# Attention in two parts of 12 and 4 groups, with the experts between them and their results joined by GpSimd during the last four

### What does this kernel compute?

```python
xn = (x - mean) / sqrt(var + 1e-5)                 # over the 256 features
qkv = xn @ w_qkv                                   # 16 heads of 16
attn = softmax(where(causal, q @ k.T / 16, -1e30))
a = (attn @ v).reshape(...) @ w_o
w, e = top_k(softmax(xn @ gate_w.T), 2)            # 2 of 8 experts, weights normalised
f = sum over the 2 of w * (silu(xn @ gate[e]) * (xn @ up[e])) @ down[e]
out = x + a + f
```

### What does the change do?

Attention is called twice, for groups 0 to 11 and 12 to 15, with `experts` between. `experts` projects the first 12 blocks of 512 tokens (6144 of the 8192 tokens) and stores them to `part_d` instead of keeping `acc`; two tiles `part` take turns, loaded with x and stored. During groups 12 to 15 GpSimd multiplies the experts' rows by their weights and adds them to the rows of `part_d` (for the last four blocks, to x). `project_last` projects the last 2048 tokens after attention. Sending rows and splitting weights move into groups 3 to 11, LayerNorm's root to GpSimd, and the first operands of attention are loaded before the last LayerNorm block's stores.

```diff
 # layernorm_qkv: GpSimd, behind the split of block n
+            def root(n):
+                wait_alone(pool, veps_done, n + 1, passed)
+                nc.gpsimd.tensor_tensor(inv[:, :], veps[:, :], minus_half[:, :], ALU.pow).then_inc(rooted, 1)
 # experts: SyncE
+            def load_x(m, b):
+                sp.dma_start(part[b][:, :, :], x_t[bass.ds(m, 1)].squeeze(0)).then_inc(block_loaded[b], 16)
+            def store_part(m, b):
+                sp.wait_ge(proj_added, FREE + JT * (m + 1))
+                sp.dma_start(part_t[bass.ds(m, 1)].squeeze(0), part[b][:, :, :]).then_inc(part_stored[b], 16)
             def step(n, r, k):
                 if not last_ones(n, XG):
                     sp.wait_ge(xT_done, n + 1)
                     sp.wait_ge(scattered[r % YR], 16 * HALVES * (XG // YR * k + r // YR + 1))
                     load_rows(n + XG, r)
-                if r % JT == JT - 1 and not below(n, GI) and not last_ones(n, GI):
+                more = projecting(n) and not (isinstance(n, int) and n >= PROJ_END - GI)
+                if r % JT == JT - 1 and more:
                     b = r // JT
                     sp.wait_ge(oT_done, n - GI + 1)
                     load_block(2 * k + b, b)
+                ended = not isinstance(n, int) or GI + JT <= n < PROJ_END + JT
+                if r % JT == 1 and ended:
+                    store_part(2 * k - 2 - (r == 1), r // JT ^ 1)
+                if r % JT == 2 and ended and not (isinstance(n, int) and n >= PROJ_END - GI + JT):
+                    b = r // JT ^ 1
+                    sp.wait_ge(part_stored[b], 16 * (k - (b == 1)))
+                    load_x(2 * k - (r == 2), b)
 # attention, closing part: GpSimd, per block m, spread by JOIN_STEPS
+                    for rank in range(2):
+                        ys = join.ys[q][rank]
+                        for j in range(JT):
+                            tile = m * JT + j
+                            nc.gpsimd.tensor_scalar(ys[:, j, :], ys[:, j, :], weights[:, rank, tile:tile + 1], None,
+                                                    ALU.mult).then_inc(weighed, 1)
...
+                        for half in range(2):
+                            cols = slice(half * JT // 2, (half + 1) * JT // 2)
+                            nc.gpsimd.tensor_tensor(base[:, cols, :], base[:, cols, :], ys[:, cols, :], ALU.add
 # project_last: per tile t of 16
+                nc.vector.tensor_tensor(oT[t % RING][:, :, :], o_in[b][:, :, cols], inv_in[b][:, :, cols], ALU.mult).then_inc(oT_done, 1)
...
+                for c in range(KC):
+                    last = nc.tensor.matmul(pP[t % RING][:, 0:D], oT[t % RING][:, c, :], w_o_sb[:, c, :],
+                                            start=c == 0, stop=c == KC - 1)
...
+                nc.vector.tensor_tensor(rows_of, pP[t % RING][:, 0:D], rows_of, ALU.add).then_inc(proj_added, 1)
 # program
+            attend(range(0, HELD), None)
+            experts(nc, rows, slot_d, tile_expert, ffn, y_d, ident_h, x, o_d, sums_d, inv_d, w_o_sb, part_d)
+            join = Join(nc, throughout, low, part_d, y_d, x, out)
+            attend(range(HELD, GROUPS), join)
+            project_last(nc, o_d, sums_d, inv_d, w_o_sb, join)
```

More of the change, by code:

```diff
@@ L188 @@
 assert LOW_TILES == (BATCH - 1) * BATCH_TILES
-assert all((i + 1) * CHUNK <= (g + 1) // HGS * BATCH_TILES * 2 * D for g, of in CHUNKS_AT.items() for i in of)
+assert all((i + 1) * CHUNK <= (g + 2) // HGS * BATCH_TILES * 2 * D for g, of in CHUNKS_AT.items() for i in of)
 class Values:
@@ L465, in step @@
                                         ALU.subtract).then_inc(xn_lo_done, 1)
+                if not is_block(n, NBLK - 1):
+                    root(n + 1)
             every_block(pool, step)
@@ L690, in load_qk_of, with __init__ @@
                               ).then_inc(loaded, 16)
-def attention(nc, ops, split_d, v_all, o_d, sums_d, slots, tokens, slot_d, clear, rows, xn_d, ends, tile_expert, space, weights, ident, w_largest, w_o, w_o_sb, gate_up, down, stage, ffn):
-    with ExitStack() as ctx:
+class AttentionState:
+    def __init__(self, nc, ctx):
         def sb(name, shape, dt=F32):
             return ctx.enter_context(nc.sbuf_tensor(name, shape, dt))
-        def ps(name, shape, dt=F32):
-            return ctx.enter_context(nc.psum_tensor(name, shape, dt))
@@ new lines, in __init__ @@
+        self.pe_passed = sem("pe_passed")
+        self.scores_done = sem("scores_done")
+        self.exp_done = sem("exp_done")
+        self.masked = sem("masked")
+        self.pv_done = sem("pv_done")
+        self.ring_written = sem("ring_written")
+        self.bank_read = [sem(f"bank_read{b}") for b in range(PM_RING)]
+        self.shift_max = sem("shift_max")
+        self.shift_step = sem("shift_step")
+        self.shift_loaded = [sem(f"shift_loaded{c}") for c in range(NCH)]
+        self.o_copied = sem("o_copied")
@@ new lines, in __init__ @@
+        self.o_stored = [sem(f"o_stored{u}") for u in range(2)]
+class RouteWork:
+    def __init__(self, sb, sem):
+        self.j_int = sb("j_int", [1, SLOT_TILES, EXPERTS], I32)
+        self.j_f = sb("j_f", [1, SLOT_TILES, EXPERTS])
+        self.j_e = sb("j_e", [1, SLOT_TILES])
+        NT = TOK // P
+        full = [P, NT, EXPERTS]
+        self.z = sb("z", full)
+        self.ez = sb("ez", full)
+        self.prb = sb("prb", full)
+        self.eq = sb("eq", full)
+        self.cand = sb("cand", full)
+        self.hot = [sb(f"hot{r}", full) for r in range(2)]
+        self.sel = sb("sel", full)
+        self.quarter = sb("quarter", [P, NT, EXPERTS // 2])
+        self.pair = sb("pair", [P, NT, EXPERTS // 4])
+        self.mx = sb("mx", [P, NT])
+        self.total = sb("total", [P, NT])
+        self.inv = sb("inv_total", [P, NT])
+        self.best = [sb(f"best{r}", [P, NT]) for r in range(2)]
+        self.first = sb("first", [P, NT])
+        self.tk = [sb(f"tk{r}", [P, NT]) for r in range(2)]
+        self.counts = sb("counts", [P, 2, CH])
+        self.cum = self.z[:, :, :].rearrange("p t e -> p (t e)").rearrange("p (e t) -> p e t", t=NT)
+        self.pos = self.ez
+        self.tiles_i = sb("tiles_i", [P, EXPERTS], I32)
+        self.tiles_i2 = sb("tiles_i2", [P, EXPERTS], I32)
+        self.tiles_f = sb("tiles_f", [P, EXPERTS])
+        self.begins = sb("begins", [P, EXPERTS])
+        self.largest = sb("ffn_largest", [P, 2])
+        self.largest_w = sb("ffn_largest_w", [2, 1])
+        self.power_w = sb("ffn_power_w", [2, 1], I32)
+        self.power_diag = sb("ffn_power_diag", [2, 2])
+        self.power = sb("ffn_power", [P, 2])
+        self.inv_power = sb("ffn_inv_power", [P, 2])
+        self.square = sb("square", [P, 1])
+        self.before_tile = self.counts[:, 0, :].rearrange("p (t e) -> p t e", e=EXPERTS)
+        self.in_tile = self.counts[:, 1, :].rearrange("p (t e) -> p t e", e=EXPERTS)
+        self.w_step = sem("w_step")
+        self.largestT_done = sem("largestT_done")
+        self.power_spread = sem("power_spread")
+        self.route_step = sem("route_step")
+        self.z_done = sem("z_done")
+        self.ez_done = sem("ez_done")
+        self.total_done = sem("total_done")
+        self.inverted = sem("inverted")
+        self.max_done = sem("max_done")
+        self.prb_done = sem("prb_done")
+        self.eq_done = sem("eq_done")
+        self.cand_done = sem("cand_done")
+        self.first_done = sem("first_done")
+        self.hot_done = sem("hot_done")
+        self.sel_done = sem("sel_done")
+        self.counted = sem("counted")
+        self.count_chain = sem("count_chain")
+        self.begins_done = sem("begins_done")
+        self.chain = sem("chain")
+        self.j_made = sem("j_made")
@@ new lines, with __init__, base @@
+class Join:
+    def __init__(self, nc, ctx, low, part_d, y_d, x, out):
+        self.last = ctx.enter_context(nc.sbuf_tensor("last_rows", [P, TOK // P - HELD_BLOCKS * JT, D], F32))
+        self.part_t = part_d.rearrange("(n j p) d -> n p j d", j=JT, p=P)
+        self.y_t = y_d.rearrange("(r n j p) d -> r n p j d", r=2, j=JT, p=P)
+        self.x_t = x.rearrange("b (n j p) d -> (b n) p j d", j=JT, p=P)
+        self.out_t = out.rearrange("b (n j p) d -> (b n) p j d", j=JT, p=P)
+        at = [[low[:, (3 * q + i) * JT:(3 * q + i + 1) * JT, :] for i in range(3)] for q in range(JOIN_RING)]
+        self.bases = [of[0] for of in at]
+        self.ys = [of[1:] for of in at]
+    def base(self, m):
+        if m < HELD_BLOCKS:
+            return self.bases[m % JOIN_RING]
+        return self.last[:, (m - HELD_BLOCKS) * JT:(m - HELD_BLOCKS + 1) * JT, :]
@@ new lines, in attention, with sb, ps, sem @@
+def attention(nc, groups, state, join, ops, split_d, v_all, o_d, sums_d, slots, tokens, slot_d, clear, rows, xn_d, ends, tile_expert, space, weights, ident, w_largest, w_o, w_o_sb, gate_up, down, stage, ffn):
+    with ExitStack() as ctx:
+        stands = f"_{groups.start}"
+        def sb(name, shape, dt=F32):
```

(242 more changed lines are left out.)

306 lines of the change are left out of this document (166 added, 140 removed).

### What does the profiler show before the change?

The page is one execution under the profiler, slowest core; times in us unless marked ns, Lnnn a source line. Parts: engine busy times, 40 slices in busy tenths (PEclk is TensorE's granted clock), DMA queues, the critical chain, the costliest instruction groups (busy, mean ns, idle before and its releaser), DMA issues. The chain is left out here.

```text
span 2153.5 us, 55754 instructions
## 1 busy us (share of the span) xinstructions
PE 1904.2 (88%) x20908; PEld 884.1 (41%) x20909; DVE 1635.2 (76%) x2050; ACT 1556.2 (72%) x3229; POOL 682.3 (32%) x995
## 2 busy tenths in 40 slices
PE   5886699999999999999999999999999799999940
PEld 3553233333333333333333333333332588888840
DVE  6664999898889988898988989889894234444447
ACT  4664288888888888888888888888889555555520
POOL 4322122031333333343233333433323133333320
PEclk9998599999999999999999999999999899999975
DMA  5776335222231422313313143130311445555549
GB/s 164 237 238 152 71 118 159 88 39 31 62 76 34 80 49 59 82 35 80 55 53 76 34 88 66 49 78 31 81 32 46 140 137 158 185 165 173 175 141 352
DMA packets 153830, 224.50 MB, mean 104 GB/s; under 512 B 22017, under 2 KB 108302, under 8 KB 153616
## 3 DMA queue, kind: packets, MB, share of 16 engines
q1 hardware_dynamic: 126928, 160.57, 29.2%
q0 software_dynamic: 13056, 33.65, 4.4%
q10 hardware_dynamic: 13632, 27.34, 3.3%
HBM read 125.39 MB, written 97.66 MB: 104 GB/s over the span
## 5 line engine op out<-in xcount | busy, mean ns | idle before, releaser
L1305 ACT ACTIVATE prob<-pS 128x512 f32<-128x512 f32 (+3 forms) x2560 | 1204.4, 535 | 203.9 <-PE pS L1367 168.7
L1141 DVE TENSOR_REDUCE part_max<-pM 128x2 f32<-128x1024 f32 (+1 forms) x1024 | 1161.7, 1187 | 110.3 <-PE pM L1339 96.9
L1388 PE MATMUL pO<-prob,v_op 128*32 128x256 f32 (+1 forms) x9216 | 711.3, 380 | 26.7 <-ACT oT_sb L1276 26.4
L1367 PE MATMUL pS<-q_op,k_op 50*128 50x512 f16 (+3 forms) x2560 | 524.1, 355 | 39.3 <-ACT prob L1305 39.0
L1339 PE MATMUL pM<-k_op,q_op 48*128 48x512 f16 (+3 forms) x2560 | 483.2, 354 | 45.5 <-DVE part_max L1141 29.5
L1367 PEld LDWEIGHTS pS<-q_op,k_op 50*128 50x128 f16 x2560 | 148.2, 93 | 540.6 <-ACT prob L1305 484.8
L1090 POOL TENSOR_SCALAR_AFFINE_SELECT prob<-prob 128x512 f32<-128x512 f32 x256 | 163.1, 637 | 613.3 <-ACT prob L1305 601.4
L1388 PEld LDWEIGHTS pO<-prob,v_op 128*32 128x32 f32 x9216 | 183.9, 108 | 335.2 <-issue 167.7
L1673 PE MATMUL pGU<-xgT,v_low 128*128 128x256 f16 x1728 | 204.5, 276 | 2.5 <-ACT xgT L1584 2.4
L1673 PEld LDWEIGHTS pGU<-xgT,v_low 128*128 x1728 | 170.0, 99 | 33.6 <-issue 4.2
L1339 PEld LDWEIGHTS pM<-k_op,q_op 48*128 48x128 f16 x2560 | 131.6, 95 | 81.7 <-DVE part_max L1141 54.4
(11 more groups left out here) (168 smaller groups left out, 1351.2 us busy)
## 6 DMA issues: line engine op xcount, KB each, us to landing
slot_d<-clear ACTq DMA_DIRECT2D x36, 514.0 KB, 3.4
split_d<-parts SPq DMA_DIRECT2D x64, 256.0 KB, 2.5
rows<-xn_d SPq DMA_DIRECT2D x64, 256.0 KB, 3.5
ys<-y_d SPq DMA_DIRECT2D x32, 512.0 KB, 11.0
q_op<-split_d SPq DMA_DIRECT2D x96, 128.0 KB, 4.4
k_op<-split_d SPq DMA_DIRECT2D x96, 128.0 KB, 7.5
rows<-slot_d SPq DMA_DIRECT2D x36, 257.0 KB, 2.7
xg<-slot_d SPq DMA_DIRECT2D x36, 257.0 KB, 2.9
```

The costliest lines, as they stand in the source:

```text
L1141: nc.vector.tensor_reduce(part_max[c % 2][:, :, pairs[0], qt % QT, slot], pM[bank][:, :, 0:w], AX.X, ALU.max).then_inc(bank_read[bank], 1)
L1305: nc.scalar.activation(prob[s % RING][:, h, w0:CH], pS[score_bank(GH * s + h)][:, w0:CH], ACT.Exp, scale=kappa).then_inc(exp_done, 1)
L1367: nc.tensor.matmul(pS[score_bank(GH * s + h)][:, w0:CH], k_op[u][rows, i, kt * P:(kt + 1) * P], q_op[u][rows, i, c * CH + w0:(c + 1) * CH] ...
L1388: last = nc.tensor.matmul(pO[h * VW:(h + 1) * VW, w0:w1], v_op[u][:, kt, h, :], prob[s % RING][:, h, w0:w1], start=kt == 0 and x == 0, sto ...
```

### What were the times without the change?

| stretch or item | value |
|---|---|
| TensorE busy, DVE, ScalarE, GpSimd | 1904.2, 1635.2, 1556.2, 682.3 us |
| one attention group | about 90.5 us; TensorE some 85, GpSimd some 30 |
| tile of the experts' stage with projection | 5.24 us (1850.32 to 1855.56) |
| the same without | 4.44 to 4.73 us |
| DVE waiting for ScalarE's root in LayerNorm | 39.7 us, 15 times |
| first wait of attention for `k_op` | 13.1 us |
| GpSimd scalar multiply 128x256, add 128x512 (float32) | 928 and 1270 ns |
| 514 KB store `slot_d<-clear`, issue to landing | 3.4 us |
| first transfer of `combine` | at 2080.72 us |

### What was predicted before the run?

The prediction took the kernel as a row of stages, each priced alone. Stage changes gave 46 us faster, late x loads took back 53 and a lower clock perhaps 3, hence 2164 us, between 2122 and 2192.

### Faster or slower?

Change in run time: +2.5%.

The changed kernel takes 2208.3 us (median of 8, 2204.6 to 2220.0) against 2155.1 us for the kernel before: 1.0253 times as long, with a 95% interval of 1.0233 to 1.0274. It is slower by 53 us. The time lies above the 2164 us forecast and above the range of 2122 to 2192. The span of the profiled execution is 2210.3 us, 56.8 more than before.

What follows compares the result with a forecast made beforehand.

Steps and rivals of the forecast that it cites:

- GpSimd's join of the experts' rows: Last four attention groups, steps without a diagonal mask: expected to fit, 50 us of a 90.5 us group beside some 14.
- the stages' balance: Sum of the stage changes before the late x loads are counted: 46 us faster.
- the end stage: Short stage after attention: sums, reciprocal, inverse out and in, sixteen tiles of about 1.1 us, store; estimated at 47 us.
- the closing stage: Adds the experts' rows to `acc`: 78 us in which TensorE does nothing, of which some 73 go.
- the restart: Stopping attention and starting it again around the experts' stage: about 10 us more.
- the first operands: Loaded earlier for attention; together with LayerNorm's root on GpSimd they may give 18 us.
- sixteen projections leave the experts' stage: Experts' stage: sixteen projections fewer at about 0.77 us each, 12 us off.
- ten late x loads, waiting: Experts' stage: x load issued one tile too late, so the projection waits 5.3 us in each of ten blocks, 53 us.
- slower clock behind them: Experts' stage: a lower TensorE clock after the gaps, perhaps 3 us more.
- the direction: Whole kernel: slightly more than the gain is given back, so slower, with chance 0.62.

### Why the kernel became slower, and where the prediction held

**The main cause.** In the experts' stage the changed kernel reloads a tile with x for each block of 512 tokens, and SyncE issues that load only in the step two tiles ahead of the block's first divide. Each of SyncE's steps waits for the scatter of its own tile, so SyncE runs about three tiles behind TensorE, and the load goes out 5.4 to 7.2 us into the tile that needs it. DVE's divide waits in front of the rest of its work, and the projection holds TensorE: ten times, 62.4 us of waiting and some 25 us for the lower clock behind it, 87.6 us in the trace. The store of the tile's old rows is not what held the load back; it had landed 1.0 to 3.0 us before each of the ten. With the store and the load issued three steps earlier and nothing else changed, the kernel took 2128.0 us instead of 2208.3. With the late load alone put into the kernel before, that took 2258.5 us instead of 2154.6, with thirteen such stalls. So the cause is shown from both sides.

On this the Trainium skill, in "DMA: Bandwidth & Descriptors", section "Anatomy of one DMA — SWDGE (gpsimd) path", says that the DMA engines do not wait on semaphores: a wait is served by the issuing sequencer before it sends the transfer on. The trace agrees: in each of the ten blocks the x load left 0.4 to 0.6 us behind the row load that stands in front of it in SyncE's order and waits for the scatter; DVE's divide began 4.0 to 4.7 us after that.

**The second cause.** GpSimd's join of the experts' rows fits into a group by its amount, as forecast (63 us busy of 95), but its last pieces stand in GpSimd's queue right ahead of the mask of step 36, the first diagonal step of the group's last columns. TensorE waited 2.3 us for that mask in groups 12 to 14 and 3.85 in the last, and then ran at the lower clock for a stretch (0.50 granted from 1975 to 1985 us, for one). With the join's arithmetic left out the kernel with the early load fell from 2128.0 to 2105.2 us; with all the arithmetic kept, more of it early in the group and its last piece in step 33 instead of 35, it took 2105.5.

**Point by point.** The forecast put the stages' balance at 46 us faster without the stalls, or 2108 us; with both faults mended (load and store three steps earlier, the join's last piece two steps sooner) the kernel takes 2105.5. That the two lie so close is partly luck: the end stage, put at 26 us below the closing stage, came out 35.7 below it, while the restart and the first operands came out 1.6 and 3.3 us worse than forecast. The terms, as the changed kernel shows them where nothing else is said:

| step of the forecast | forecast, us | measured, us |
|---|---|---|
| closing stage gone, short end stage in its place | 73 less, 47 more | 77.8 to 42.1 |
| stop and restart of attention | +10 | +11.6 |
| sixteen projections leave the experts' stage | -12 | 5.24 against 4.4 to 4.5 a tile, about -12 |
| root on GpSimd, earlier first operands | -18 | -14.7 |
| ten late x loads, waiting | +53 | +62.4 |
| slower clock behind them | +3 | +25 |
| join in the last four groups | 0 | +23 |
| opening of the experts' stage, up to its ninth gate product | not in the sum | -3.9 |

The measured column adds up to 56 us, and the span grew by 56.8. The restart is read from the kernel with both faults mended: from its last scatter, at 1698.7, to the end of group 15, at 2060.8, are 362.1 us against 347.5 before, less the 3.0 by which group 11, after which attention now stops, is shorter. The join's 23 is the rest of the 37.7 by which the last four groups grew in the changed kernel, and also what the time fell by when the join's arithmetic was left out.

The mechanism and the direction were right: the x load one tile late, ten blocks, more than the gain. Three sizes were off, and together they explain why the time lies outside the range.

1. The wait was put at 5.3 us for each block; it was 5.4 to 7.9, 6.24 on average. The load was to leave 5.5 us into the tile and to land in 3.7; it left after 6.1 on average, and the divide that needs it began 4.2 later. SyncE's lag had been read from a stage that does not store `part`. In the kernel before with the late load and no such store the load left after 5.5 us and the wait was 5.58; that the store makes the difference is likely but was not tested alone.
2. The clock behind the waits was put at 3 us for all ten; it cost 25, 2.5 for each. With the next one this is the step that failed worst. The opening of the experts' stage in the kernel before already showed the price: after a TensorE gap of 6 us its first gate product took 5.12 us instead of 2.79. The forecast saw a clock effect and didn't multiply it by ten.

```profile
1688.86 1.04 PE L1661 MATMUL pXT<-ident_h,rows 128*128 128x128 f16 x8 [5.98 <-DMA rows<-slot_d]
...
1691.10 5.12 PE L1673 MATMUL pGU<-xgT,v_low 128*128 128x256 f16 x24 [1.21 <-ACT xgT L1584]
...
1697.86 2.79 PE L1673 MATMUL pGU<-xgT,v_low 128*128 128x256 f16 x24 [1.20 <-ACT xgT L1584]
```

3. The join was put at nothing, judged by GpSimd's busy time alone: 50 us of work beside 14 fits into 90.5. It does, although a group of the kernel before takes 89.2 us and not 90.5. What had to be asked was when GpSimd reaches the next mask, and the pieces in steps 24 to 35 left no slack there. This and its clock cost made 23 us that the sum didn't have.

The price of the join's pieces was well read: 1.27 us for an add of 128x512 and 0.92 for a multiply of 128x256. The Trainium skill, "GPSIMD Engine Reference", section 3.1 "Elementwise — side-by-side cycle accounting", gives about 2.6 cycles an element for a two-input add, an estimate of 1.1 us for 512 elements at its 1.2 GHz before dispatch; the trace's 1.27 us lies 0.16 above it.

### What carries over to other kernels?

A transfer's place in an in-order issuing queue counts from when that queue reaches it: measure how many tiles the queue runs behind, and put each load that far ahead plus its landing time. Work given to a little-used engine is free only if it ends before the next thing on that engine that the bottleneck waits for, so the slack at that point decides, not the busy share. Price every gap of TensorE with the slow stretch that follows it, and multiply by how often it comes.

### What did the runs show of the hardware?

A short gap can cost more than its length, and not always the same. TensorE's wait of 2.3 us for the mask stands near the end of each group, and the clock falls behind it. In the kernel with the store and x load three steps earlier, such a wait ended at 1797.1 us, and the granted clock was 0.50 until past 1825; in the changed kernel a wait of the same length ended at 1880.0, and the clock was back at 1.00 by 1885. Why the two differ is not shown. The first two lines below are the two stretches; the third is the group of the first kernel that holds most of its slow stretch and one more such wait. It took 101.8 us where 89.2 are needed; groups 13 and 14 of the changed kernel took 94.9 and 96.9 (clock 0.95 and 0.92).

```profile
1800.00:1825.00 25.00, 24.95 (x173) 6.28 (x173) 15.61 (x15) 15.07 (x35) 10.89 (x15) 0.50 0.88 199
...
1885.00:1890.00 5.00, 4.17 (x56) 1.52 (x59) 4.96 (x6) 4.39 (x12) 1.90 (x5) 1.00 1.12 231
...
1807.00:1908.80 101.80, 96.31 (x1030) 29.95 (x1028) 81.12 (x77) 77.83 (x169) 62.53 (x78) 0.85 0.41 108
```

GpSimd was busy for 62.66 of 89.20 us beside DVE without slowing it: in the group after the restart, with the join's last piece two steps sooner, DVE's 77 instructions took 80.47 us; with the join's arithmetic left out, and GpSimd busy for 13.84 us, they took 80.49.
